# Reordering the opening of a graph GRU kernel: second adjacency load, V's low tables, p_r of step 3

## The diff under test

SyncE issues the second adjacency load right behind the first, which gets a semaphore of its own, ahead of the first transposing DMA. TensorE waits for V's low table of a layer at the first product that reads it, and not at the start of the step. In step 3, p_r is finished before the fourth aggregate instead of after it. VectorE converts the first adjacency before the moments of pair 2, and the second adjacency and V's second low table before the statistics of pair 3; later low tables come at the start of their step, and the new state of step 2 comes ahead of step 3's work on p_hn. GpSimd's sums of the first states move to later places for pairs 1 and 2 and to an earlier one for pair 3.

```diff
--- before.py
+++ after.py
@@ -128,7 +128,8 @@
         s_w_in = [sem(f"w_in{i}") for i in range(3)]
         s_x_in = [sem(f"x_in{i}") for i in range(GP)]
         s_x_later = sem("x_later")
-        s_adj_in = sem("adj_in_sem")
+        s_adj_first = sem("adj_first_in")
+        s_adj_in = sem("adj_later_in")
         s_out = [sem(f"out_sent{i}") for i in range(2)]
         s_out_last = [sem(f"last_out_sent{i}") for i in range(len(LAST))]
         s_pool_own = sem("pool_own")
@@ -269,7 +270,7 @@
                                               hN[:, pair, :, :, :].rearrange("p t c d -> p (t c d)"))
 
             def load_adj(q, w):
-                wait(sp, s_adj_in, 16 * q)
+                wait(sp, s_adj_in, 16 * (q - 1))
                 wait(sp, s_a, before(q))
                 sp.dma_start(adj_in[w][:, :, :], adj_v[q]).then_inc(s_adj_in, 16)
 
@@ -320,10 +321,10 @@
             sp.dma_start(w_raw, weight.rearrange("l d e -> d l e")).then_inc(s_w_in[2], 16)
             sp.dma_start(hh_raw, w_hh.rearrange("(g f) e -> f g e", g=3)).then_inc(s_w_in[1], 16)
             load_first_x(2)
-            load_adj(0, 0)
+            sp.dma_start(adj_in[0][:, :, :], adj_v[0]).then_inc(s_adj_first, 16)
+            sp.dma_start(adj_in[1][:, :, :], adj_v[1]).then_inc(s_adj_in, 16)
             first_features(0)
             load_first_x(3)
-            load_adj(1, 1)
             first_features(1)
             load_adj(2, 0)
             first_features(2)
@@ -419,8 +420,6 @@
                         return nc.tensor.matmul(out, table[:, 1, c:c + D], m[0], start=False, stop=stop)
 
                     V = VT[:, layer, :, :]
-                    if k < GSTEPS and k % GP == 0:
-                        wait(pe, s_weights, layer + 1)
                     if k < GP:
                         if k == 0:
                             pe.wait_ge(s_hidden, 1)
@@ -431,10 +430,12 @@
                         products(p_hn, 2, WT, (hi, lo), True, True).then_inc(s_phn, 1)
                         wait(pe, s_z, k)
                         products(p_z, 1, WT, (hi, lo), True, False)
+                        wait(pe, s_agglo, k + 1)
+                        if k == 0:
+                            pe.wait_ge(s_weights, 1)
+                        products(p_r, 0, V, (ahi, alo), False, True).then_inc(s_pr, 1)
                         if k == GP - 1:
                             aggregate(k)
-                        wait(pe, s_agglo, k + 1)
-                        products(p_r, 0, V, (ahi, alo), False, True).then_inc(s_pr, 1)
                         products(p_z, 1, V, (ahi, alo), False, True).then_inc(s_pz, 1)
                         if k < GP - 1:
                             aggregate(k)
@@ -447,6 +448,8 @@
                         wait(pe, s_ht0, 16 * (pair + 1))
                     wait(pe, s_r, k)
                     products(p_r, 0, WT, (hi, lo), True, False)
+                    if k < GSTEPS and k % GP == 0:
+                        wait(pe, s_weights, layer + 1)
                     wait(pe, s_agglo, k + 1)
                     products(p_r, 0, V, (ahi, alo), False, True).then_inc(s_pr, 1)
                     wait(pe, s_t, k)
@@ -720,19 +723,19 @@
                 nc.vector.tensor_reduce(w_max[:, 2:3], hh_raw, AX.XY, ALU.max, apply_absolute_value=True
                                         ).then_inc(s_max, 1)
                 weight_scales()
+                adjacency_tile(0, 0)
                 wait(dve, s_stats_own, 3)
                 moments_of(2, 0)
-                adjacency_tile(0, 0)
                 dve.wait_ge(s_whi, 1)
                 nc.vector.scalar_tensor_tensor(WT[:, 1, :], p_hn[:, 0:G3], scales[:, 1:2], WT[:, 0, :],
                                                ALU.mult, ALU.subtract).then_inc(s_hidden, 1)
                 layer_weights_lo(0)
                 aggregated_lo(-1)
                 biases()
+                adjacency_tile(1, 1)
+                layer_weights_lo(1)
                 dve.wait_ge(s_x_in[3], 16)
                 statistics(3, 1)
-                adjacency_tile(1, 1)
-                layer_weights_lo(1)
 
             def result_parts(k):
 
@@ -794,7 +797,9 @@
 
             def adjacency_tile(q, w):
 
-                wait(dve, s_adj_in, 16 * (q + 1))
+                if q == 0:
+                    dve.wait_ge(s_adj_first, 16)
+                wait(dve, s_adj_in, 16 * q)
                 nc.vector.tensor_scalar(A[:, q, :, :], adj_in[w][:, :, :], 0.0, S_A,
                                         ALU.not_equal, ALU.mult).then_inc(s_a, 1)
 
@@ -841,6 +846,9 @@
                     return
                 if real(k - 1):
                     sums(k - 1)
+                for l, at in enumerate(LO_AT, 2):
+                    if k == at:
+                        layer_weights_lo(l)
                 if 1 <= k < GP:
                     aggregated_lo(k - 1)
                 if 1 <= k < GP - 1:
@@ -858,22 +866,19 @@
                     adjacency_tile(*p)
                 if real(k - 1):
                     minus_n(k, *cuts(k - 1)[0])
-                    if k >= GP:
+                    if k >= GP - 1:
                         new_state(k, *cuts(k - 1)[0])
                 if real(k):
                     wait(dve, s_phn, k + 1)
                     wait(dve, s_r, k + 1)
                     nc.vector.scalar_tensor_tensor(ru[k % 2][:, :], p_hn[:, :], bias_hn[:, :], ru[k % 2][:, :],
                                                    ALU.add, ALU.mult).then_inc(s_t, 1)
-                if 1 <= k < GP:
+                if 1 <= k < GP - 1:
                     new_state(k, *cuts(k - 1)[0])
                 if k == 0:
                     moments_of(3, 1)
                 if k >= GP - 1:
                     aggregated_lo(k)
-                for l, at in enumerate(LO_AT, 2):
-                    if k == at:
-                        layer_weights_lo(l)
 
             start()
             run(dve, step)
@@ -922,16 +927,17 @@
                 first_lo(1, 1)
                 scale_shift(2, 0)
                 first_sum(0)
-                first_sum(1)
                 first_lo(2, 0)
                 scale_shift(3, 1)
+                first_sum(1)
                 gated_state(0)
-                first_sum(2)
                 first_lo(3, 1)
                 gated_state(1)
                 state_lo(0)
+                first_sum(2)
                 gated_state(2)
                 state_lo(1)
+                first_sum(3)
 
             def state_lo(o):
 
@@ -970,8 +976,6 @@
                                             .to_broadcast([128, CH, D]), ALU.mult).then_inc(s_ym, 1)
                 if split(k - 1):
                     state_lo(k - 1)
-                if k == GP - 1:
-                    first_sum(k)
                 if real(k):
                     gated_state(k)
                 if k == LAST_SPLIT + 2:
```

## The program it belongs to

```python
A = (adj != 0).astype(x.dtype)
h = jnp.maximum(_layernorm(x, axis=-1), 0.0)
for l in range(5):
    m = jnp.einsum('bnd,de->bne', h, weight[l])
    agg = jnp.einsum('bij,bid->bjd', A, m)
    gi = agg @ w_ih.T + b_ih
    gh = h @ w_hh.T + b_hh
    i_r, i_z, i_n = jnp.split(gi, 3, axis=-1)
    h_r, h_z, h_n = jnp.split(gh, 3, axis=-1)
    r = jax.nn.sigmoid(i_r + h_r)
    z = jax.nn.sigmoid(i_z + h_z)
    n = jnp.tanh(i_n + r * h_n)
    h = (1.0 - z) * n + z * h
out = x + h * nodemask[..., None]
```

## The kernel as it stood

| | before |
|---|---|
| time, median of 3 runs (lowest to highest) | 410.3 us (409.41 to 410.54) |
| time of the profiled execution | 410.21 us |
| its span | 408.4 us |
| PE busy | 391.2 us (96%) |
| DVE busy | 343.1 us (84%) |
| ACT busy | 306.1 us (75%) |
| POOL busy | 272.3 us (67%) |
| DMA queue q1, share of 16 engines | 49.7% |

### Profiler output for the unedited kernel

One profiled execution on the slowest core, in us unless ns is written; L12 is line 12 of the kernel. 1 busy time (PEld: TensorE's weight loads), 2 busy tenths in 40 slices (PEclk: granted clock), 3 DMA queues, 4 the chain that ended last, 5 costly groups with the idle time before them and its releaser, 6 DMA issues.

```text
span 408.4 us, 6650 instructions
## 1 busy us (share of the span) xinstructions
PE 391.2 (96%) x2123; PEld 208.7 (51%) x2123; DVE 343.1 (84%) x640; ACT 306.1 (75%) x490; POOL 272.3 (67%) x244
## 2 busy tenths in 40 slices
PE   3898999999999999999999999999999999999994
PEld 2444455555555555555555555555555555555552
DVE  5885888888998889889898988988988868787877
ACT  4875787878777687978787777878787677677763
POOL 4584656666768768676867668777867855544645
PEclk9999999999999999999999999999999999999998
DMA  6753754646443737365653566475634343533233
GB/s 203 179 132 70 125 113 106 111 97 113 95 78 79 168 66 180 54 154 79 163 82 62 113 125 151 81 165 62 146 68 78 79 77 59 96 53 54 51 79 103
DMA packets 125151, 42.35 MB, mean 104 GB/s; under 512 B 99062, under 2 KB 125116, under 8 KB 125116
## 3 DMA queue, kind: packets, MB, share of 16 engines
q1 hardware_dynamic: 124496, 41.63, 49.7%
q10 hardware_dynamic: 620, 0.30, 0.3%
HBM read 13.34 MB, written 4.19 MB: 43 GB/s over the span
## 4 chain that ended last, share of the span: by engine, by line
PE 83%; DVE 5%; ACT 3%; DMA 3%; issue 3%; POOL 2%; SPq 0%; DVEq 0%; POOLq 0%; ACTq 0%
PE p_agg L400 15%; PE p_r L417 8%; PE p_r L419 8%; PE p_r L418 8%; PE p_z L419 8%; PE p_z L418 8%; PE p_z L417 8%; PE p_hn L419 4%; PE p_hn L417 4%; PE p_hn L418 4%; PE p_in L419 4%; PE p_in L418 4%; PE p_in L417 4%; ACT h L488 1%; DMA adj_in<-in_adj 1%
## 5 line engine op out<-in xcount | busy, mean ns | idle before, releaser
L940 POOL TENSOR_TENSOR hT<-h,hT 128x512 f16<-128x512 f32 x77 | 89.6, 1164 | 113.3 <-ACT hT L572 113.1
L950 POOL TENSOR_TENSOR zh<-z,h 128x512 f32<-128x512 f32 (+1 forms) x81 | 111.4, 1375 | 4.7 <-ACT z L566 3.3
L400 PE MATMUL p_agg<-A,hN 128*128 128x256 f16 x640 | 82.9, 273 | 2.0 <-DVE A L798 0.9
L512 ACT ACTIVATE agg<-p_agg 128x512 f16<-128x512 f32 x80 | 47.8, 597 | 38.2 <-PE p_agg L400 37.7
L400 PEld LDWEIGHTS p_agg<-A,hN 128*128 128x128 f16 x640 | 62.4, 98 | 27.2 <-issue 3.0
L824 DVE TENSOR_TENSOR ru<-ru,p_in 128x512 f32<-128x512 f32 (+1 forms) x81 | 55.0, 680 | 22.1 <-PE p_in L419 22.0
L566 ACT ACTIVATE z<-p_z,bias_z,scales 128x512 f32<-128x512 f32 x79 | 61.5, 778 | 10.1 <-PE p_z L419 10.1
L559 ACT ACTIVATE ru<-p_r,bias_r,scales 128x512 f32<-128x512 f32 x80 | 61.0, 763 | 4.6 <-PE p_r L419 4.3
L866 DVE SCALAR_TENSOR_TENSOR ru<-p_hn,bias_hn,ru 128x512 f32<-128x512 f32 x80 | 59.4, 742 | 3.8 <-ACT ru L559 3.7
L792 DVE TENSOR_TENSOR agg<-p_agg,agg 128x512 f16<-128x512 f32 x80 | 54.5, 682 | 2.0 <-ACT agg L512 1.8
L572 ACT ACTIVATE hT<-h 128x512 f16<-128x512 f32 x77 | 48.1, 625 | 6.0 <-DVE h L815 3.7
(11 more groups left out here) (128 smaller groups left out, 749.9 us busy)
## 6 DMA issues: line engine op xcount, KB each, us to landing
adj_in<-in_adj SPq DMA_DIRECT2D x16, 512.0 KB, 4.3
xs<-in_x SPq DMA_DIRECT2D x16, 256.0 KB, 4.4
out<-adj_in SPq DMA_DIRECT2D x14, 256.0 KB, 2.5
hN<-hT SPq DMA_TRANSPOSE x77, 3.1
h<-in_L_gnn_weight SPq DMA_DIRECT2D x1, 320.0 KB, 5.0
hT<-hN SPq DMA_TRANSPOSE x16, 3.0
out<-adj_in ACTq DMA_DIRECT2D x1, 256.0 KB, 2.4
out<-h SPq DMA_DIRECT2D x2, 128.0 KB, 2.4
```

What stands on the lines that cost most here:

```text
L400: t = nc.tensor.matmul(p_agg[w][:, b * N:(b + 1) * N], hN[:, pair, part, 2 * b + hf, :], A[:, pair, 2 * b + hf, :], start=(m == 0), stop=( ...
L940: nc.gpsimd.tensor_tensor(hT[:, pair, 1, :], h[:, pair, :], hT[:, pair, 0, :], ALU.subtract).then_inc(s_lo, 1)
L950: nc.gpsimd.tensor_tensor(zh[k % 2][:, cols], z[k % 2][:, cols], h[:, slot(k), cols], ALU.mult).then_inc(s_zh, 1)
```

## Timing with the edit

The edit saved 1.1% of the run time.

The changed kernel takes 405.56 us (median of 4 runs, 405.26 to 406.07) against 410.03 us for the kernel before (409.41 to 410.54) in the same session: a ratio of 0.9893, 95% interval 0.9874 to 0.9912. The profiled execution took 405.39 us, and its span is 403.6 us where it was 408.4.

The account below looks back on a forecast made before the run. TensorE was taken to bound the kernel: 4.7 us of its opening waits less 1.0 left standing gives 3.7 us, and 410.3 - 3.7 = 406.6 us, taken as 406.8. The range was 405.6 to 408.8 us, 8 times in 10.

Parts of the forecast that it names:

- 1.5 us in steps 0 to 2: TensorE's waits in the first steps: 2.5 us could go, less 1.0 us left standing.
- 2.2 us in steps 3 to 5: TensorE's later waits: two of 1.0 and 0.9 us on the aggregate's low part, 0.3 us for a transposed state.
- TensorE bounds the kernel and that gains of the opening come out one to one: TensorE, busy all 300 us from 100 to 400 us: gains or losses before 50 us show fully at the end.
- what can be gained is the idle time before 50 us: TensorE's opening, once the weights have arrived: five groups of waits, together 4.7 us, are all that can be gained.
- the moved table work of later layers costs nothing on the path: VectorE's low tables of later layers: moving them costs nothing on the path, as VectorE has slack.
- the early second adjacency takes about 0.85 us off: Second aggregate: the second adjacency, issued right behind the first load, lands before it is needed, so about 0.85 us goes.
- the first aggregate starts 0.5 us earlier and p_r follows at once: Start: converting the first tile before pair 2's moments gains about 0.5 us; waiting later for V's low table frees p_r.
- p_r of step 3 ahead of that step's aggregate, with the earlier sum, closes the two late waits of 1.0 and 0.9 us: Step 3: ScalarE does its gate while TensorE aggregates; with GpSimd's earlier sum, late waits of 1.0 and 0.9 us vanish.
- about 1 us of the waits would stand, in steps 0 and 1: Steps 0 and 1: VectorE has more in a row, so about 1 us of the 4.7 us stays, as an estimate.
- The way to end slower: First transposing DMA waits 5.0 us behind the second adjacency; only 3.7 us come back, giving 411.6 us; chance of slower 0.04.

## Looking back

### Why the prediction came out as it did

The main cause of the 4.5 us: three moves (p_r of step 3 finished ahead of that step's aggregate, the new state of step 2 taken ahead of step 3's work on p_hn, GpSimd's sum of pair 3 made earlier) close two waits of TensorE for the low part of the aggregate, in steps 4 and 5, and a smaller one for a transposed state in step 3. With those three put back the kernel took 408.02 us instead of 405.56, and TensorE won nothing in steps 3 to 5, where the changed kernel wins 2.7 us. Another 0.9 us come from V's low tables of later layers, and about 1.2 us from the first steps.

The forecast was 406.8 us, between 405.6 and 408.8; the measured 405.56 us lies at its fast end. Its terms were 1.5 us in steps 0 to 2 (2.5 us of waits less 1.0 left standing), 2.2 us in steps 3 to 5 and nothing later; the profiles show 1.2, 2.7 and 0.9 us. Two terms fell short by 0.5 and 0.9 us, and a third, 0.3 us too large, hid a part of that.

Point by point:

- That TensorE bounds the kernel and that gains of the opening come out one to one: held. By the start of the 18th of the 80 aggregates, at 99 us in the kernel before, TensorE is 4.82 us ahead, and the spans differ by as much, 4.8.
- That what can be gained is the idle time before 50 us: this step failed. 0.94 us came later, 0.31 us each at the starts of steps 8, 12 and 16. The prediction said that the moved table work of later layers costs nothing on the path because VectorE has slack; it left out that TensorE was waiting for those tables. VectorE made each one behind the low aggregate, and TensorE waited for it ahead of a product that does not read it. With the tables and their waits put back the kernel took 406.89 us. The wait is hard to see in the page: a matmul's row is 0.38 us long where the next can start 0.22 us behind it, so a loss of 0.31 us between starts shows as 0.14 us of idle time. The three stood at 57, 77 and 97 us in the kernel before, ahead of the full stretch from 100 us that the forecast rested on; the stretch in front of it was not full, 49.58 us of 50:

```profile
50.00:100.00 50.00, 49.58 (x268) 26.14 (x267) 42.65 (x81) 40.06 (x66) 32.06 (x30) 1.00 0.57 102
```

This term is about as large as what the gain exceeds the forecast of 3.5 us by.
- That the early second adjacency takes about 0.85 us off: right as a wait, wrong as a gain. The wait of the second aggregate is gone, and the load lands long before it is needed. But with the late load, and VectorE's old order at the start, put back the kernel took 405.43 us, the same. In the traces the early load is 0.8 us ahead at the aggregate made in step 0 and 0.2 us at the one made in step 2: ScalarE's work on the first state of pair 3, the gates and the high aggregate, from about 21.5 to 25.7 us with hardly a pause, sets when step 2 can go on, and TensorE waits there for most of what it has won (0.76 us in that step from start to start, 0.21 with the late load).
- That the first aggregate starts 0.5 us earlier and p_r follows at once: failed. The first aggregate started at 13.20 us (12.82 before) and p_r at 14.18 (14.06 before). In this profile the products of the weights ahead of that aggregate (128x384 float32, in pairs) started 1.37 and 1.28 us apart, where they started 0.75 and 0.64 us apart in the kernel before, with the clock listed as granted in full in both; why is open. It cost nothing: where the aggregate did start early, at 12.04 us in the run with p_r of step 3 put back, p_r waited 0.9 us for the low part of W. VectorE starts to make that part at 13.52 us in the changed kernel instead of 12.86. Putting the adjacency's conversion ahead of the moments pushed a small operation on the variance (var_s) into GpSimd's subtraction (hN); the first row is of the kernel before, the others of the changed one:

```profile
11.84 0.17 DVE L782 TENSOR_SCALAR var_s<-moments 128x4 f32<-128x4 f32 x1
...
12.35 1.15 POOL L910 TENSOR_TENSOR hN<-h,hN 128x512 f16<-128x512 f32 x1 [2.06 <-ACT hN L507]
12.64 0.89 DVE L785 TENSOR_SCALAR var_s<-moments 128x4 f32<-128x4 f32 x1
```

It took 0.89 us (12.64 to 13.53) instead of 0.17, and the subtraction ran from 12.35 to 13.50. With the late load and VectorE's old order at the start put back it took 0.17 us again, and p_r started at 13.60 us. The Trainium skill, page "SBUF — State Buffer", section "Who interferes with whom", says that VectorE in some modes and GpSimd hold a shared port for a whole instruction and that the second to come waits; the trace agrees in that the one ends 0.03 us behind the other. The moved wait for V's first low table is worth 0.5 us all the same in this order: with the later tables and that wait put back p_r started at 14.72.
- That p_r of step 3 ahead of that step's aggregate, with the earlier sum, closes the two late waits of 1.0 and 0.9 us: right in kind, too small in size, and a third move was not named. Together with the state of step 2 they are worth 2.7 us. The size is a matter of reading: these two waits and the one for the transposed state are listed with 1.0, 0.9 and 0.3 us, but from start to start TensorE loses 1.15, 1.04 and 0.45 us there, 2.6 together. The three moves overlap: p_r put back alone costs 1.09 us in steps 3 and 4, the state alone 0.37, and the sums, put back beside the late adjacency, 0.42 in step 5; that is 1.9 us, not 2.7. In step 5 p_r or the state of step 2 can be put back alone and the wait stays closed.
- That about 1 us of the waits would stand, in steps 0 and 1: 0.4 us does by the list of waits, 0.76 us from start to start, and it stands in step 2.
- The way to end slower, the first transposing DMA held up behind the second adjacency: did not come about. It was issued at 10.32 us (10.40 before), and the product that reads its result started at 14.18, 0.06 us after the low part of W was done. What the late load had held up was the second transposing DMA: it landed 4.7 us after its issue in the kernel before and 3.1 us in the changed one.

Open: how much of the 1.2 us of the first steps belongs to which part, since putting back the adjacency, or the adjacency and the sums, left 1.0 and 0.8 of them; whether the early load pays with VectorE's old order at the start, which was not tried; and whether the later tables had to move at all, or only TensorE's waits for them.

### What to carry to other kernels

Look at the place of an operation in its engine's program before looking at that engine's load: a table made behind the wrong neighbour, or a wait at the head of a step instead of at the first reader, cost 0.3 us in each of three layers on engines with slack. Several small reorderings around one wait cover for each other, so put them back together before naming one as the cause or dropping one as useless. A wait that goes away early is only worth what the next engine's chain leaves of it: follow it to the next wait before adding it to the sum, and count TensorE's gaps from start to start.

### What the runs showed of the hardware

The same 512 KB load, issued behind a transposing DMA and a 256 KB load, landed 4.3 us after its issue in one profile and 5.0 and 5.1 us in two others (12.36 to 16.69, 12.40 to 17.4 and 12.23 to 17.35 us). The kernels that wait for it mostly spread more: 409.00 to 410.96 us before, 405.00 to 406.66 with the adjacency put back and 406.18 to 406.93 with the sums put back as well, against 406.22 to 406.33, 406.82 to 406.96, 407.95 to 408.11 and 405.45 to 405.74 in four that load it early. With 4 to 8 runs each this is seen, not proved; the changed kernel itself, which loads it early, spread from 405.26 to 406.07.

A VectorE operation on 128 by 4 values took from 0.17 to 0.89 us in the changed kernel. At its place in the start it took 0.8 to 1.2 us in the five kernels that run it beside GpSimd's subtraction, and 0.17 us in the three that do not. How small it is says little of its price when GpSimd is at work beside it.
